# Decoder layer, attention stage: statistics and evacuations interleaved by tile on VectorE, the row norm taken from the variance, p log p ahead of the second inverse deviation, maxima and exponentials ahead of means

## What was changed

VectorE: the maxima of q come ahead of its sums; the sum of squares and the mean square of the scores move from behind the normalisation to ahead of the addition of the attention; the statistics of tile b are taken behind the addition of tile b + 1 instead of behind all eight; the last four evacuations of V alternate with the normalisation of tiles. GpSimd: the subtraction of the maxima comes ahead of that of the means; p log p comes ahead of the second inverse deviation; two products of 128x8 are new, the variance times the squared inverse deviation, which is the mean square of a normalised row. ScalarE: the exponential comes ahead of the square; the squares of the transposed yn are gone, and eight copies of the identity, scaled by that mean square, take their place; the square root of the score comes ahead of them. TensorE: instead of two products of -0.5 with the squares, one of -0.5 * 256 with the scaled identity.

```diff
@@ -93,7 +93,7 @@
         seq_rows = sb("seq_rows", [P, G, P], BF16)
         first_head = sb("first_head", [P, P], BF16)
         head_of_row = sb("head_of_row", [P, HEADS])
-        neg_half = sb("neg_half", [P, P])
+        neg_half_d = sb("neg_half_d", [P, P])
         before = sb("before", [P, P], BF16)
         ones_bf = sb("ones_bf", [P, P], BF16)
         tiny = sb("tiny", [P, 1])
@@ -169,6 +169,7 @@

         norm_next = (carve(G, 6), carve(G, 2), carve(G))
         ctx_norm = carve(G)
+        spread_y, square_y = carve(G), carve(G)
         sum_pl = carve(P)
         mean_sq = carve(P)
         l2 = carve(P)
@@ -272,7 +273,7 @@
                 step(pool.memset(before[:, :], 1.0))
                 keep(before[:, :], [[1, P]], 0, -1, ALU.is_gt, 0.0)
                 step(pool.memset(ones_bf[:, :], 1.0))
-                step(pool.memset(neg_half[:, :], -0.5))
+                step(pool.memset(neg_half_d[:, :], -0.5 * D))
                 step(pool.memset(tiny[:, :], 1e-9))
                 step(pool.memset(eps_col[:, :], EPS))
                 step(pool.memset(ones8[:, :], 1.0))
@@ -342,6 +343,7 @@
         stats_b, moments_b, rstd_b, yn_ready = (
             sem("stats_b"), sem("moments_b"), sem("rstd_b"), sem("yn_ready", FREE))
         ynt_psum, ynt_ready = sem("ynt_psum"), sem("ynt_ready")
+        spread_y_done, square_y_done = sem("spread_y_done"), sem("square_y_done")
         norm_ready, ctx_row_loaded = sem("norm_ready", FREE), sem("ctx_row_loaded")
         sem_idx1 = sem("idx1_done")
         dist_psum, dist_sq_ready, dist_ready = sem("dist_psum"), sem("dist_sq_ready", FREE), sem("dist_ready", FREE)
@@ -435,10 +437,10 @@
                 def turn(f, k, n):
                     if f is not None:
                         q = heads(q_buf)
+                        pool.wait_ge(max_q_done, f + 1)
+                        pool.tensor_tensor(heads(c2), q, per_head(max_q), ALU.subtract).then_inc(shifted, 1)
                         pool.wait_ge(mean_q_done, f + 1)
                         pool.tensor_tensor(heads(c1), q, per_head(mean_q), ALU.subtract).then_inc(centred, 1)
-                        pool.wait_ge(max_q_done, f + 1)
-                        pool.tensor_tensor(heads(c2), q, per_head(max_q), ALU.subtract).then_inc(shifted, 1)
                     if n is not None:
                         inverse_deviation(pool, n, moments_a, eps_a, rstd_a, norm_next)
                     if k is not None:
@@ -448,13 +450,17 @@
                     if f is not None:
                         pool.wait_ge(rec_e_done, f + 1)
                         pool.tensor_tensor(heads(c2), heads(c2), per_head(rec_e), ALU.mult).then_inc(prob_done, 1)
-                    if k is not None:
-                        inverse_deviation(pool, k, moments_b, eps_b, rstd_b)
                     if f is not None:
                         pool.wait_ge(prob_done, f + 1)
                         pool.wait_ge(logp_done, f + 1)
                         pool.tensor_tensor(c3, c3, c2, ALU.mult).then_inc(plogp_done, 1)
-
+                    if k is not None:
+                        inverse_deviation(pool, k, moments_b, eps_b, rstd_b)
+                        pool.wait_ge(rstd_b, k + 1)
+                        pool.tensor_tensor(spread_y, moments[:, :, 1], rstd[:, :], ALU.mult).then_inc(spread_y_done, 1)
+                        pool.wait_ge(spread_y_done, k + 1)
+                        pool.tensor_tensor(square_y, spread_y, rstd[:, :], ALU.mult).then_inc(square_y_done, 1)
+                    if f is not None:
                         pool.wait_ge(variance_ready, f + 1)
                         apart(pool)
                         pool.tensor_scalar(t_dev, t_mom[:, 1:2], P / (P - 1), None, ALU.mult)\
@@ -499,10 +505,8 @@
                         for c in range(KC):
                             pe.matmul(bank(1, b)[:, 0:P], ctx_t[:, b, c, :], xn_t[:, b, c, :],
                                       start=(c == 0), stop=False)
-                        for c in range(KC):
-                            ins = pe.matmul(bank(1, b)[:, 0:P], neg_half[:, :], e_buf[:, b, c, :],
-                                            start=False, stop=(c == KC - 1))
-                        ins.then_inc(dist_psum, 1)
+                        pe.matmul(bank(1, b)[:, 0:P], neg_half_d[:, :], e_buf[:, b, 0, :],
+                                  start=False, stop=True).then_inc(dist_psum, 1)

                 def kept_queries(b):

@@ -625,10 +629,10 @@
                             act.wait_ge(at_psum, k * G + (b + 1))
                             act.activation(a_t[:, b, :], bank(1, b)[:, 0:KC * HU], ACT.Copy).then_inc(at_ready, 1)
                     if f is not None:
+                        act.wait_ge(shifted, f + 1)
+                        act.activation(c2, c2, ACT.Exp).then_inc(expd, 1)
                         act.wait_ge(centred, f + 1)
                         act.activation(c1, c1, ACT.Square).then_inc(squared, 1)
-                        act.wait_ge(shifted, f + 1)
-                        act.activation(c2, c2, ACT.Exp).then_inc(expd, 1)
                     if k is not None:
                         for b in range(G):
                             act.wait_ge(mt_psum, k * G + (b + 1))
@@ -642,14 +646,17 @@
                         for b in range(G):
                             act.activation(ctx_row[:, b, :], ctx_row[:, b, :], ACT.Square,
                                            accum_out=ctx_norm[:, b:b + 1]).then_inc(norm_ready, 1)
-                        for b in range(G):
-                            act.wait_ge(ynt_psum, k * G + (b + 1))
-                            act.activation(xn_t[:, b, :, :].rearrange("p c n -> p (c n)"), bank(1, b), ACT.Copy)
-                            act.activation(e_buf[:, b, :, :].rearrange("p c n -> p (c n)"), bank(1, b),
-                                           ACT.Square).then_inc(ynt_ready, 1)
                     if f is not None:
                         act.wait_ge(l2_in_done, f + 1)
                         act.activation(l2, mean_sq, ACT.Sqrt).then_inc(l2_done, 1)
+                    if k is not None:
+                        act.wait_ge(square_y_done, k + 1)
+                        for b in range(G):
+                            act.activation(e_buf[:, b, 0, :], ident[:, :], ACT.Copy, scale=square_y[:, b:b + 1])
+                        for b in range(G):
+                            act.wait_ge(ynt_psum, k * G + (b + 1))
+                            act.activation(xn_t[:, b, :, :].rearrange("p c n -> p (c n)"), bank(1, b), ACT.Copy)\
+                               .then_inc(ynt_ready, 1)
                     if k is not None:
                         act.wait_ge(norm_ready, k * G + (G + FREE))
                         act.wait_ge(dist_ready, k * 2 + FREE)
@@ -758,10 +765,10 @@

                         dve.wait_ge(q_ready, f * G + G)
                         q = heads(q_buf)
+                        dve.tensor_reduce(head_grid(max_q), q, AX.X, ALU.max).then_inc(max_q_done, 1)
                         dve.tensor_reduce(head_grid(sum_q), q, AX.X, ALU.add).then_inc(sum_q_done, 1)
                         dve.wait_ge(sum_q_done, f + 1)
                         dve.tensor_scalar(mean_q, sum_q, 1.0 / DK, None, ALU.mult).then_inc(mean_q_done, 1)
-                        dve.tensor_reduce(head_grid(max_q), q, AX.X, ALU.max).then_inc(max_q_done, 1)
                     if n is not None:
                         dve.wait_ge(x_loaded, n * 32 + 32)
                         moments_of(dve, n, lambda b: x_in[:, b, :], stats_a, moments_a, norm=norm_next)
@@ -782,28 +789,39 @@
                         dve.tensor_reduce(head_grid(sum_e), heads(c2), AX.X, ALU.add).then_inc(sum_e_done, 1)
                         dve.wait_ge(sum_e_done, f + 1)
                         dve.reciprocal(rec_e, sum_e).then_inc(rec_e_done, 1)
-                    if k is not None:
-                        dve.wait_ge(x_res_ready, k + 1)
-                        for b in range(G):
-                            dve.wait_ge(attn_psum, k * G + (b + 1))
-                            dve.tensor_tensor(x_res[:, b, :], x_res[:, b, :], bank(1, b), ALU.add)\
-                               .then_inc(x1_ready, 1)
-                        moments_of(dve, k, lambda b: x_res[:, b, :], stats_b, moments_b,
-                                   before_tile=lambda b: dve.wait_ge(x1_ready, k * G + (b + 1)))
-                    if f is not None:
-                        evacuate(dve, f, v_buf, b_qv_sb[:, D:2 * D], v_psum, v_ready, range(G))
-                    if k is not None:
-                        normalise(dve, k, lambda b: x_res[:, b, :], lambda b: yn[:, b, :], rstd_b, yn_ready)
-                    if f is not None:
                         dve.wait_ge(squared, f + 1)
                         dve.tensor_reduce(head_grid(sum_sq), heads(c1), AX.X, ALU.add).then_inc(sum_sq_done, 1)
-
                         dve.wait_ge(mean_q_done, f + 1)
```

(25 more changed lines are left out.)

## The computation

```
def _sparsity_score(Q):                       # Q: rows x 16 heads x 16
    l2 = jnp.linalg.norm(Q, axis=-1)
    logp = jax.nn.log_softmax(Q, axis=-1)
    prob = jnp.exp(logp)
    entropy = -jnp.sum(prob * jnp.log(prob + 1e-09), axis=-1)
    var = jnp.var(Q, axis=-1, ddof=1)
    return 0.5 * l2 + 0.3 * entropy + 0.2 * var
...
    _, top_idx = jax.lax.top_k(q_scores, MAX_F)        # 10 queries per head
    Q_sparse = jnp.take_along_axis(Q, top_idx[..., None], axis=2)
...
def _pairwise_euclidean(a, b):
    aa = jnp.sum(a * a, axis=-1)[:, None]
    bb = jnp.sum(b * b, axis=-1)[None, :]
    ab = a @ b.T
    return jnp.sqrt(jnp.maximum(aa + bb - 2.0 * ab, 0.0))
...
    x = x + attention(layernorm(x), wq, bq, wk, bk, wv, bv, wo, bo)
    x = x + warp(ctx_1024, layernorm(x))   # distances between ctx_1024 and layernorm(x)
    x = x + experts(layernorm(x), ...)
```

## The kernel as it stood

| what | value |
|---|---|
| median of three runs | 1632.94 us (1631.53 to 1632.94) |
| the profiled execution: its time, its span | 1632.8 us, 1631.0 us |
| granted TensorE clock, mean over the span | 0.851 |
| busy over the span: PE, DVE, ACT, POOL | 73%, 76%, 42%, 39% |
| one turn, from the copy of the transposed scores (L694) at 262.13 us to the next at 329.46 us | 67.3 us |
| PE busy, DVE busy, clock in 262.13 to 276.30 us | 12.29 us, 11.72 us, 0.88 |
| the same in 301.40 to 311.30 us | 9.90 us, 6.50 us, 1.00 |
| the same in 311.30 to 328.30 us | 13.16 us, 15.36 us, 1.00 |

### Its profile

How to read it: one execution, slowest core, us unless ns; L and a number is a source line. 1 busy time by engine, 2 the same in 40 slices (tenths; PEclk the granted TensorE clock), 3 DMA queues, 4 the chain that set the end, 5 groups by cost and what they waited for, 6 DMA issues and landing times. The chain is left out here.

```text
span 1631.0 us, 26357 instructions
## 1 busy us (share of the span) xinstructions
PE 1186.2 (73%) x6456; PEld 935.5 (57%) x6457; DVE 1232.0 (76%) x3193; ACT 680.9 (42%) x1768; POOL 639.5 (39%) x580
## 2 busy tenths in 40 slices
PE   5589898898988832215665099999999999998000
PEld 4478787787877720004555057676767676766000
DVE  4788878888787639976786378787878787876586
ACT  2266564665646420003444034444444444444122
POOL 4251441523415110002677623434343434334596
PEclk9799999999999765556766599999999999999555
DMA  2304043140441324905774322121212121210695
GB/s 88 99 5 142 0 141 103 39 141 13 129 130 39 91 65 127 337 29 207 248 262 152 117 63 67 63 65 60 68 61 67 59 68 58 70 55 29 226 355 198
DMA packets 130369, 176.79 MB, mean 108 GB/s; under 512 B 11660, under 2 KB 109712, under 8 KB 128016
## 3 DMA queue, kind: packets, MB, share of 16 engines
q1 hardware_dynamic: 117648, 142.53, 27.3%
q0 software_dynamic: 12672, 33.71, 5.5%
HBM read 114.05 MB, written 63.19 MB: 109 GB/s over the span
## 5 line engine op out<-in xcount | busy, mean ns | idle before, releaser
L1535 PE MATMUL bank<-arena 128*128 x544 | 241.1, 596 | 0.1
L1557 PE MATMUL bank<-arena 128*128 x1088 | 240.7, 379 | 0.6 <-ACT arena L1588 0.5
L1557 PEld LDWEIGHTS bank<-arena 128*128 128x128 f32 x1088 | 204.1, 190 | 27.4 <-issue 1.1
L1490 POOL DMA_INDIRECT pair_out_scratch<-arena x136 | 140.3, 1031 | 198.6 <-ACT arena L1595 164.5
L1632 DVE TENSOR_TENSOR arena<-bank,arena 128x512 f32<-128x512 f32 x136 | 94.0, 691 | 124.2 <-PE bank L1535 124.1
L1535 PEld LDWEIGHTS bank<-arena 128*128 128x128 f32 x544 | 104.0, 191 | 117.4 <-issue 115.7
L1188 POOL DMA_INDIRECT slots_scratch<-arena x128 | 124.0, 969 | 79.5 <-issue 73.1
L1588 ACT ACTIVATE arena<-bank 128x512 f32<-128x512 f32 x136 | 70.2, 602 | 169.7 <-PE bank L1547 169.7
L1605 ACT ACTIVATE arena<-arena 128x512 f32<-128x512 f32 x136 | 85.8, 631 | 131.7 <-DVE arena L1653 128.5
L491 PE MATMUL bank<-arena 128*128 128x256 f32 x512 | 117.7, 386 | 9.9 <-DVE arena L390 9.9
L491 PEld LDWEIGHTS bank<-arena 128*128 128x128 f32 x512 | 97.7, 194 | 25.9 <-issue 12.9
(11 more groups left out here) (263 smaller groups left out, 2771.0 us busy)
## 6 DMA issues: line engine op xcount, KB each, us to landing
arena<-slots_scratch SPq DMA_DIRECT2D x136, 129.0 KB, 2.2
arena<-x_dram SPq DMA_DIRECT2D x34, 512.0 KB, 4.5
arena<-ctx_rows_dram SPq DMA_DIRECT2D x32, 512.0 KB, 7.1
arena<-pair_out_scratch SPq DMA_DIRECT2D x32, 512.0 KB, 7.8
x_scratch<-arena SPq DMA_DIRECT2D x14, 1024.0 KB, 7.1
arena<-x_scratch SPq DMA_DIRECT2D x28, 512.0 KB, 7.9
arena<-ctx_cols_dram SPq DMA_DIRECT2D x16, 512.0 KB, 9.2
arena<-w_dram SPq DMA_DIRECT2D x16, 512.0 KB, 10.0
```

The costliest lines, as they stand in the source:

```text
L1490: pool.indirect_dma_start(out=pair_out[:, :], out_offset=bass.IndirectOffsetOnAxis(ap=dest_now[j][:, u:u + 1], axis=0), in_=y[j][:, u, :], ...
L1535: ins = pe.matmul(ps[u][:, :], xs_t[:, u, c, :], pick(w1_sb, e[u])[:, :, c, :].rearrange("p e n -> p (e n)"), start=(c == 0), stop=(c == K ...
L1557: ins = pe.matmul(ps[4 + u][:, 0:D], h_t[:, u, c, :], pick(w2_sb, e[u])[:, :, c, :].rearrange("p e n -> p (e n)"), start=(c == 0), stop=(c ...
```

## Timing with the edit

Change in run time: -1.3%.

The changed kernel takes 1610.66 us (median of four runs, 1608.48 to 1613.96); the kernel before took 1632.45 us beside it. The ratio is 0.9872 with a 95% interval of 0.9853 to 0.989: 21.8 us faster.

The account below looks back on a forecast made before the run. VectorE's order was taken to set the end of each attention turn. With the score's transpose 3.4 us earlier, seven turns give 24 us, first and last together 5: 29 us, so 1604 us, range 1592 to 1619.

Parts of the forecast that it names:

- this hold: VectorE's normalisation: 4.52 us because its first tile waits for GpSimd's p log p; p log p moved earlier gives back 1.3 us.
- The alternation by tile: Tail of the turn: 2.71 us of statistics go into VectorE's gaps between additions, part of 2.8 us leaving the tail.
- The held mean square: VectorE ahead of the additions: GpSimd stretches the moved scaled mean square until 308.4; TensorE waits about 1.5 us.
- the price of 1.4 us: Tail of the turn: 1.4 us given back because the mean square falls at about 306.9 while GpSimd multiplies until 308.4.
- a case with 4% for being slower: TensorE's waits behind later additions cost full clock: 0.88 over half each turn, 4 to 5 us more, about 1637 us; chance 0.04.
- The end of the turn: Tail of each attention turn: TensorE's transpose of the scores waits for VectorE's score and releases the next turn.
- mostly hidden: Ahead of the score's transpose: one of two distance products goes, about 1.2 us for four tiles, mostly without effect.
- the forecast's 3.4: Tail of a middle attention turn: the score's transpose comes 3.4 us earlier than 329.09; seven turns give 24 us.
- 2.8 and 1.3 less 1.4: Turn's tail: 2.8 us from moved statistics and sum of squares, 1.3 from earlier p log p, 1.4 back for mean square.
- The first and last turns: Attention stage, outside the seven middle turns: these two together give 5 us.

## Afterwards

### Why the kernel became faster, and by less than forecast

The change made the kernel 21.8 us faster, 1632.45 to 1610.66 us; the forecast was 29 us and 1604 us. Its range held the time; its gain was a third too large. The forecast took 3.4 us off each of seven turns of the attention stage; in the profiles the seven turns became 2.3 us shorter, 67.3 to 65.0 us on average.

**The main cause: VectorE is no longer held by GpSimd's p log p while it normalises, and its work is laid into the gaps of the turn's tail.** P log p ahead of the inverse deviation, as the only edit to the kernel before, gave 1619.64 us, 13.3 us faster: the eight normalisations take 2.67 us instead of 4.52, and TensorE, which waits for the first of these rows, idles 0.84 us instead of 2.69. In the changed kernel it is a condition as well: put back behind, with all else changed, the kernel took 1634.89 us, because one normalisation of 0.4 us takes 4.30 us, until GpSimd's 4.51 us operation ends. The forecast read this hold from the trace rightly. By the Trainium skill, SBUF — State Buffer, section "Who interferes with whom", VectorE and GpSimd share a pair of SBUF ports: a VectorE instruction with two SBUF inputs contends with one of GpSimd that reads SBUF, and one in a two-port mode, which a `tensor_scalar` can enter, is blocked whole when GpSimd issued first. The traces agree, with 4.30 us for a `tensor_scalar` and 1.85 us for a `scalar_tensor_tensor` as for a `tensor_tensor`, both with two SBUF inputs, while the `tensor_reduce` beside the same GpSimd product keeps its 2.23 us.

**The alternation by tile: right.** The forecast put the statistics into the gaps between the additions. With the alternation undone the kernel took 1621.63 us, 11.0 us more; with the same clock in the w_o products (attention times the output weights) a turn is 2.2 us longer.

**The held mean square: the hold was foreseen, its price was not.** The forecast said that the moved mean square would be held by GpSimd until its product ends, that the additions would start about 1.4 us later for it and that TensorE would wait about 1.5 us. The trace has 1.85 us for the operation and 1.88 us of idle time. The step that failed is the price of 1.4 us: it took the hold as a delay of the tail and left the clock to a case with 4% for being slower. The runs show a small delay and a large cost of the clock. The idle time was followed by half the clock, 0.50 at its lowest, in all seven turns, and the second half of the w_o products took 5.38 us instead of 3.6. In a variant with the mean square as a plain product, held just as long, two turns kept the clock there. From VectorE's reciprocal of the summed exponentials, which starts about with those products, to the end of the turn they took 21.3 us, and the turns that lost it 23.0 us. With the two small operations on GpSimd, so that VectorE is not held, it was 21.0 us. So the wait costs about 0.35 us at full clock, since GpSimd's p log p and inverse deviation set the first normalised row in both cases, and half the clock costs 1.7 us: 2.0 us for the 1.4. That last variant took 1596.44 us, 14 us less than the changed kernel. By the Trainium skill, TensorE: Matmul & The Clock Gate, section "What's actually happening", a clock gate follows how busy TensorE has been of late. The runs agree in so far as the clock fell in those products only behind the 1.9 us of idle time; it did not fall behind it every time.

**The end of the turn: on another engine.** The forecast took VectorE's score as the end of the turn, and the distance product that the row norm from the variance saves as "mostly hidden". After the change the score is ready 0.3 us before TensorE's fourth distance is through, so that TensorE's distances end the turn. With the squares put back the kernel took only 1613.53 us, 2.9 us more, which looks as if the part were hidden. But that variant kept the full clock in the w_o products of all seven turns behind the same idle time, and from the reciprocal on it takes 23.5 us against 21.3: the part is worth 2.1 us per turn, 1.2 us since the distances begin earlier, with one ScalarE operation per tile instead of two, and 1.0 us since four distances take 2.7 us of TensorE instead of 3.6. What this part gave, the clock took back.

**The stretch ahead of the reciprocal: left at nothing.** The forecast had no term for it, and it became about 0.5 us longer, 41.4 to 41.9 us. TensorE, done sooner with the distances, idles 1.50 and 0.89 us near the start of the turn and then has half the clock for about 3.4 us. With the squares put back it idles 0.60 and 0.89 us, keeps the full clock in the last six of the seven turns, and needs 41.4 us in the middle ones.

**The sum: near for a reason that is in part luck.** The tail lost 4.8 us before the hold and the clock are charged (25.8 to 21.0 us), and the forecast's 3.4 with its 1.4 added back is 4.8 too. But its stated terms, 2.8 and 1.3 less 1.4, make 2.7 us; the other 0.7 us had no term, nor had the statistics in the gaps, while the part called hidden is worth 2.1 us and the block with the sum of squares, forecast at 2.8 us, was worth 1.9. Undone one by one, the parts give more than 4.8 us together, so their worths cannot be added. Against these 4.8 us stand 2.0 us for hold and clock and 0.5 us ahead of the reciprocal, which leaves the measured 2.3.

**The first and last turns: too large.** The forecast gave them 5 us together; the profiles show 2.4 and 0.4 us.

**The slower case** of the forecast, a lower clock over half of each turn for 4 to 5 us, did not come at that size: the low clock in the w_o products lasted about 3.4 us of a turn and cost 1.7.

Open is what decides whether the clock falls. The same 1.9 us of idle time in the w_o products was followed by half the clock in seven turns of seven in the changed kernel, in five of seven where the mean square was written as a plain product, in two where the alternation was undone, in none where the squares were put back. The clock also fell behind other idle times, in the kernel before too, and not behind each of them. What the maxima and exponentials ahead of the means are worth was not tried alone; the trace shows a small cost in it, told below.

### What to carry to other kernels

Before a VectorE operation that reads two SBUF tensors, or a `tensor_scalar` from SBUF to SBUF, is moved, look what GpSimd runs at that time: it may last until GpSimd's operation ends. Long GpSimd operations belong where VectorE only reduces, takes statistics or reads PSUM: beside a p log p of 4.5 us the statistics and additions of the changed kernel kept their 0.4 us each. Price an idle time of TensorE of near 2 us in an otherwise full stretch with the clock that may follow: here the wait cost 0.35 us and the clock 1.7. Ask after a change which engine now ends the stretch, since a saving that was hidden may no longer be. When one part is undone to find its worth, compare the granted clock of like stretches first: a part worth 2.1 us per turn showed as 0.

### What the runs showed that was not expected

The form of the operation does not matter for the hold: `scalar_tensor_tensor` took 1848 ns and `tensor_tensor` 1850 ns in the same place, against 274 ns for the first in the kernel before and 293 ns for the addition behind it, when GpSimd rests.

The new order of the maxima brings a second held operation. GpSimd starts on the maxima while VectorE still sums, and the mean of the query heads, which took 228 ns, now takes 1.62 us in every turn (all instances: duration min/median/max, first and last start):

```profile
L771 DVE TENSOR_SCALAR arena<-arena x8: 1617/1622/1625, 35.8 to 478.2; 128x128 f32<-128x128 f32 x8
```

It cost little, at most 0.2 us: from the copy of the scores to the reciprocal it is 41.39 us with this order and the squares put back, and 41.22 us with the old order and p log p moved alone, both in turns that have the full clock throughout.
